# Both expert layers of a transformer block as three float32r products, their weights split into parts during the attention

**Trace summary.** One profiled execution on the slowest core, in us unless ns is written; L12 is line 12 of the kernel. 1 busy time (PEld: TensorE's weight loads), 2 busy tenths in 40 slices (PEclk: granted clock), 3 DMA queues, 4 the chain that ended last, 5 costly groups with the idle time before them and its releaser, 6 DMA issues.

```text
span 189.3 us, 2460 instructions; the slowest of 8 cores (186.2 to 189.3 us)
## 1 busy us (share of the span) xinstructions
PE 180.3 (95%) x782; PEld 135.2 (71%) x782; DVE 149.4 (79%) x313; ACT 107.8 (57%) x220; POOL 40.0 (21%) x66
## 2 busy tenths in 40 slices
PE   6979799999999999999999999999999989999993
PEld 3555658576888888867778788877876756786682
DVE  2548567979999978999998999999999878923231
ACT  3155877698686679446683476666557050453330
POOL 0112846600896000006830023000000001100000
PEclk9999999999999999999999999999999999999999
DMA  3998871006991000000000000000000000000000
GB/s 74 288 323 225 278 304 55 0 0 201 273 372 74 0 3 4 2 3 0 0 9 0 0 3 0 0 3 4 0 3 2 0 0 0 0 3 0 0 28 28
DMA packets 6284, 12.12 MB, mean 64 GB/s; under 512 B 2560, under 2 KB 4096, under 8 KB 6144
## 3 DMA queue, kind: packets, MB, share of 16 engines
q1 hardware_dynamic: 6272, 11.98, 20.2%
HBM read 11.66 MB, written 0.31 MB: 63 GB/s over the span
## 4 chain that ended last, share of the span: by engine, by line
PE 56%; DVE 24%; DMA 10%; SPq 4%; issue 4%; ACT 1%; DVEq 0%
PE pS L1047 12%; PE pO L1069 12%; PE pS L1012 10%; DMA wq_sb<-in_wq 8%; DVE plo L854 7%; DVE psums L864 6%; PE pO L1023 5%; DVE acc L717 4%; PE pY L956 3%; PE pX L978 2%; PE pY L978 1%; DVE z_turned L690 1%; DMA z_back<-sums 1%; SPq L302 1%; SPq L305 1%
## 5 line engine op out<-in xcount | busy, mean ns | idle before, releaser
L1047 PE MATMUL pS<-qT,kT 128*128 128x512 f32 x192 | 50.1, 397 | 0.0
L535 ACT ACTIVATE phi<-pS 128x1024 fp32r<-128x1024 f32 x32 | 33.1, 1034 | 29.3 <-PE pS L1047 29.1
L1047 PEld LDWEIGHTS pS<-qT,kT 128*128 128x128 f32 x192 | 35.8, 188 | 8.7 <-issue 1.0
L854 DVE TENSOR_TENSOR plo<-p,phi 128x1024 fp32r<-128x1024 f32 x32 | 39.0, 1220 | 2.2 <-ACT p L541 1.6
L1069 PE MATMUL pO<-phi,v 128*128 128x512 f32 x128 | 37.0, 411 | 0.0
L541 ACT ACTIVATE p<-pS 128x1024 f32<-128x1024 f32 x32 | 33.1, 1035 | 0.0
L864 DVE TENSOR_TENSOR psums<-psums,p 128x1024 f32<-128x1024 f32 x24 | 29.2, 1218 | 0.1
L1069 PEld LDWEIGHTS pO<-phi,v 128*128 128x128 f32 x128 | 23.9, 188 | 5.7 <-ACT phi L535 0.5
L363 POOL TENSOR_TENSOR root_y<-root_v,pool_c 128x2 f32<-128x2 f32 (+2 forms) x12 | 10.7, 898 | 76.5 <-DVE root_v L589 74.8
L1069 PE MATMUL pO<-plo,v 128*128 128x512 f32 x64 | 20.0, 394 | 0.3 <-DVE plo L854 0.3
L1012 PE MATMUL pS<-w_sb,hT 128*128 128x352 f32 x64 | 20.0, 460 | 0.0
(11 more groups left out here) (189 smaller groups left out, 247.3 us busy)
## 6 DMA issues: line engine op xcount, KB each, us to landing
w_sb<-in_w SPq DMA_DIRECT2D x4, 704.0 KB, 9.6
wq_sb<-in_wq SPq DMA_DIRECT2D x4, 512.0 KB, 12.7
wout_sb<-in_wout SPq DMA_DIRECT2D x4, 512.0 KB, 18.1
wmod_sb<-in_wmod SPq DMA_DIRECT2D x3, 512.0 KB, 12.7
w_sb<-in_w SPq DMA_DIRECT2D x1, 1408.0 KB, 14.2
x_rest<-in_x SPq DMA_DIRECT2D x3, 256.0 KB, 9.7
x_own<-in_x SPq DMA_DIRECT2D x1, 256.0 KB, 4.4
wkv_sb<-in_wkv SPq DMA_DIRECT2D x1, 256.0 KB, 6.7
```

What stands on the lines that cost most here:

```text
L535: nc.scalar.activation(phi[:, t % 3, :].rearrange("p (c n) -> p c n", c=CH), src, ACT.Exp, scale=16.0).then_inc(phi_ready, 1)
L854: nc.vector.tensor_tensor(plo[:, t % 2, :], p32[:, t % 3, :], phi[:, t % 3, :], ALU.subtract).then_inc(plo_ready, 1)
L1047: mm = pe.matmul(pS[t % 2][:, c, :], kT[:, a, j * P:(j + 1) * P], qT[:, g % 2, m, c * BANK:(c + 1) * BANK], start=(s == 0), stop=(s == 2))
```

**Timings so far.**

| what | value |
|---|---|
| time, median of 3 runs | 192.03 us (190.95 to 216.78) |
| profiled execution, its own time | 191.06 us |
| its span on the slowest core | 189.3 us |
| spans of the 8 cores | 186.2 to 189.3 us |
| granted TensorE clock, all cores | 0.998 to 1.000 |
| TensorE matmul busy | 180.3 us (95%) |
| TensorE weight load busy | 135.2 us (71%) |
| VectorE busy | 149.4 us (79%) |
| ScalarE busy | 107.8 us (57%) |
| GpSimd busy | 40.0 us (21%) |
| DMA | 12.12 MB, mean 64 GB/s |

**Reference program.**

```python
h = _layernorm(x) * (1 + ca) + sa
x = x + ga * attention(h)           # 2 x 1024 tokens, 256 channels, 16 query heads, 1 key/value head
h = _layernorm(x) * (1 + cb) + sb
logits = h @ router_w.T             # 8 experts
topk_vals, topk_idx = jax.lax.top_k(logits, 2)
topk_w = jax.nn.softmax(topk_vals, axis=-1)
gate, up = jnp.split(h @ w1[e].T, 2, axis=-1)      # for each chosen expert e: 256 -> 2 x 176
y = sum over chosen e of topk_w[e] * ((_silu(gate) * up) @ w2[e].T)   # 176 -> 256
x = x + gb * y
```

**Change tried.** Both expert layers are computed in three float32r products each (high x high, high x low, low x high) in place of one float32 product. The weights `w1` and `w2` are no longer loaded as float32 from SyncE. GpSimd issues a load that rounds them to float32r (the high part); ScalarE writes the negated high part into the place of the low part; a second load from GpSimd adds the full weight to it, so that weight minus high part stays there. `hT` and `aT` get high and low parts by one copy on ScalarE and one subtraction on VectorE. Buffers of earlier stages are laid over so that both parts fit. The order lists and the banks are drawn up anew for it; the excerpt gives the new lists, and leaves out the buffers and the semaphores.

```diff
-HALVED = ("kv", "kt", "qp", "qt")
+HALVED = ("kv", "kt", "qp", "qt", "at")
...
-POOL_ORDER = ["a0", "a1", "q00", "a2", "k0", "q01", "k1", "k2", "q10", "k3", "q11", "k4", "q20", "q21", "q30", "q31", "c0", "d0", "c1", "d1"]
-ROOTS = [name for name in POOL_ORDER if name[0] != "q"]
+POOL_ORDER = ["a0", "a1", "q00", "a2", "k0", "q01", "k1", "k2", "q10", "k3", "q11", "k4", "q20", "wh0", "wh1", "q21", "q30", "q31", "wh2", "wh3",
+              "c0", "d0", "wl0", "vh", "wl1", "vl", "wl2", "wl3", "c1", "d1"]
+ROOTS = [name for name in POOL_ORDER if name[0] in "akcd"]
...
-            "xt3", "qp11", "xt4", "vr3", "kv3", "qt00", "qt01", "kt0", "kv4", "qt10", "vr4", "mod1", "mod2", "kt1", "kt2", "kt3", "qt11"]
-PE_FIRST = []
-PE_MID = {1: ["qp21"], 8: ["qt20", "qt21"], 11: ["wo00", "wo01"], 12: ["wo02", "wo03"], 13: ["qp30"], 17: ["wo10", "wo11"], 18: ["wo12"],
-          19: ["qt30", "qt31"], 25: ["lg0", "wo20"], 27: ["wo21", "wo22"], 28: ["wo23"], 30: ["up0"]}
-PE_AT = {0: ["kt4", "qp20"], 14: ["qp31"], 18: ["wo13"], 24: ["ht0"],
-         32: ["z30", "z31", "wo30", "wo31", "wo32", "wo33", "up1", "up2", "at00", "up3", "at01", "down00", "ht1", "at02", "down01", "lg1", "up4", "down02", "up5", "up6", "at10", "up7", "at11", "down10", "at12", "down11", "down12"]}
+            "xt3", "qp11", "xt4", "vr3", "kv3", "qt00", "qt01", "kt0", "kv4", "qt10", "vr4", "mod1", "mod2", "kt1", "kt2", "kt3", "qt11", "qp20",
+            "kt4"]
+PE_FIRST = ["qp21"]
+PE_MID = {7: ["qt21"], 11: ["wo02", "wo03"], 14: ["qp30"], 17: ["wo10", "wo11"], 19: ["qt30"], 25: ["ht0", "lg0"], 26: ["wo21"],
+          27: ["wo22", "wo23"], 30: ["up0"]}
+PE_AT = {6: ["qt20"], 9: ["wo00", "wo01"], 14: ["qp31"], 17: ["wo12", "wo13"], 21: ["qt31"], 25: ["wo20"],
+         32: ["z30", "z31", "wo30", "wo31", "wo32", "wo33", "up1", "up2", "at00", "up3", "down00", "ht1", "lg1", "at01", "up4", "down01", "at02", "up5", "up6", "down02", "at10", "at11", "up7", "down10", "at12", "down11", "down12"]}
 
 ACT_START = ["gw", "xt0", "xt1", "xg0", "za2", "qp00", "xt2", "kv0", "qp01", "kv1", "xg1", "za3", "vh0", "kv2", "za4", "xt3", "qp10", "vh1", "xt4",
-             "kv3", "qt00", "qt01", "kt0", "qp11", "kv4", "qt10", "vh2", "vh3", "mod1", "mod2", "kt1", "kt2", "qt11", "kt3", "vh4"]
-ACT_MID = {3: ["qp21"], 9: ["oc0"], 10: ["qt21"], 20: ["qt30"], 25: ["ht0", "oc2"]}
-ACT_AT = {0: ["kt4"], 2: ["qp20"], 9: ["qt20"], 14: ["qp30"], 15: ["qp31"], 17: ["oc1"], 20: ["qt31"], 25: ["ex0"]}
-ACT_END = ["oc3", "silu0", "silu1", "silu2", "at00", "silu3", "at01", "ht1", "at02", "ex1", "silu4", "silu5", "silu6", "at10", "silu7", "at11",
-           "at12"]
+             "kv3", "qt00", "qt01", "kt0", "qp11", "kv4", "qt10", "vh2", "vh3", "mod1", "mod2", "kt1", "kt2", "qt11", "kt3", "vh4", "kt4"]
+ACT_MID = {9: ["oc0", "qt20", "qt21"], 22: ["qt31"], 25: ["ht0", "oc2"]}
+ACT_AT = {0: ["qp20", "qp21"], 7: ["wn0"], 10: ["wn1"], 15: ["qp30", "qp31"], 17: ["oc1"], 19: ["qt30", "wn2"], 25: ["wn3", "hh0", "ex0"], 27: ["vn"]}
+ACT_END = ["oc3", "silu0", "silu1", "silu2", "at00", "silu3", "ht1", "hh1", "at01", "ex1", "silu4", "silu5", "at02", "silu6", "at10", "at11",
+           "silu7", "at12"]
 
 DVE_START = ["zo0", "zo1", "cs", "st2", "me0", ">a1", "ws", "<a1", "st3", "vr0", "st4", "me1", ">a2", ">k0", "vr1", "<a2", "<k0", ">k1", "ks0",
              "vr2", "sr", "vl0", "qs00", ">k2", "<k1", "ks1", "qs01", "vl1", "<k2", "vr3", "ks2", ">k3", "qt00", "qs10", "kt0", "qt01", "<k3", "ks3",
-             "vr4", ">k4", "vl2", "vl3", "qs11", "<k4", "kt1", "ks4", "qt10", "qt11", "kt2", "kt3", "vl4", "kt4"]
-DVE_MID = {1: ["rows"], 6: ["qs21"], 9: ["qt20"], 10: ["wo00"], 11: ["wo02", "wo03"], 19: ["wo13", ">c0"], 20: ["x0", ">d0"], 25: ["lg0"],
-           27: ["wo23"]}
-DVE_AT = {3: ["qs20"], 8: ["s0"], 9: ["qt21", "y0"], 10: ["wo01"], 15: ["s1"], 16: ["qs30", "qs31"], 17: ["y1", "wo10", "wo11"], 18: ["wo12"],
-          19: ["qt30", "<c0"], 21: ["qt31", "<d0"], 23: ["m0", "s2"], 25: ["y2", "rw0", "wo20"], 26: ["wo21", "wo22"]}
-DVE_END = ["z30", "z31", "wo30", "wo31", "wo32", "wo33", "gated0", ">c1", "gated1", "<c1", "x1", ">d1", "gated2", "<d1", "m1", "gated3", "lg1",
-           "rw1", "gated4", "gated5", "gated6", "gated7", "out0", "out1"]
+             "vr4", ">k4", "vl2", "vl3", "qs11", "<k4", "kt1", "ks4", "qt10", "qt11", "kt2", "kt3", "vl4", "kt4", "rows"]
+DVE_MID = {9: ["y0", "wo00", "wo01"], 18: ["wo12", "wo13", ">c0"], 19: ["x0", ">d0"], 26: ["wo22"], 27: ["wo23"]}
+DVE_AT = {3: ["qs20"], 5: ["qs21"], 7: ["s0"], 8: ["qt20", "qt21"], 10: ["wo02", "wo03"], 15: ["s1"], 16: ["qs30", "qs31"],
+          17: ["y1", "wo10", "wo11"], 18: ["<c0"], 19: ["<d0", "qt30"], 21: ["qt31"], 23: ["m0", "s2"], 24: ["lg0"],
+          25: ["hl0", "y2", "rw0", "wo20", "wo21"]}
+DVE_END = ["z30", "z31", "wo30", "wo31", "gated0", "wo32", "wo33", ">c1", "gated1", "<c1", "x1", ">d1", "at00", "<d1", "m1", "gated2", "gated3",
+           "hl1", "lg1", "at01", "rw1", "gated4", "at02", "gated5", "gated6", "at11", "at10", "gated7", "at12", "out0", "out1"]
...
-            for job in ("xt4", "kt4", "mod1", "mod2"):
-                sp.wait_ge(ready(job), nth(job))
-            for i in range(4):
-                sp.dma_start(w1_sb[:, i, :, :, :].rearrange("p k e f -> p (k e f)"), w1[i, :, :]).then_inc(dma_w1[i], 16)
-            sp.dma_start(w2_sb[:, :, :].rearrange("p r f -> p (r f)"), w2).then_inc(dma_w2, 16)
...
+            def w1_piece(part, i):
+                return (w1_hi, w1_lo)[part][:, i, :, :, :].rearrange("p k e f -> p (k e f)")
+
+            def load_w1_high(i):
+                if i == 0:
+
+                    for job in ("xt4", "kt4", "kv4", "vr4", "mod1", "mod2"):
+                        pool.wait_ge(ready(job), nth(job))
+                pool.dma_start(w1_piece(HI, i), w1[i, :, :]).then_inc(dma_w1_hi[i], 16)
+
+            def load_w1_low(i):
+                pool.wait_ge(w1_negated, i + 1)
+                pool.dma_start(w1_piece(LO, i), w1[i, :, :], accum_op=ALU.add).then_inc(dma_w1_lo[i], 16)
+
+            def load_w2_high():
+                pool.wait_ge(ready("qt31"), nth("qt31"))
+                pool.dma_start(w2_hi[:, :, :].rearrange("p r f -> p (r f)"), w2).then_inc(dma_w2_hi, 16)
+
+            def load_w2_low():
+                pool.wait_ge(w2_negated, 1)
+                for a, b in ((0, 6), (6, RT)):
+                    pool.dma_start(w2_lo[:, a:b, :].rearrange("p r f -> p (r f)"), w2[:, a * D:b * D], accum_op=ALU.add).then_inc(dma_w2_lo, 16)
+
             for name in POOL_ORDER:
-                if name[0] == "q":
+                if name == "vh":
+                    load_w2_high()
+                elif name == "vl":
+                    load_w2_low()
+                elif name[:2] == "wh":
+                    load_w1_high(int(name[2]))
+                elif name[:2] == "wl":
+                    load_w1_low(int(name[2]))
+                elif name[0] == "q":
                     query_norm(int(name[1]), int(name[2]))
                 else:
                     power(name)
...
+            def negate_w1(i):
+
+                act_e.wait_ge(dma_w1_hi[i], 16)
+                nc.scalar.activation(w1_lo[:, i, :, :, :].rearrange("p k e f -> p (k e f)"),
+                                     w1_hi[:, i, :, :, :].rearrange("p k e f -> p (k e f)").bitcast(F32), ACT.Copy, scale=-1.0).then_inc(w1_negated, 1)
...
-                    whole(job, aT[:, r, :].rearrange("p r q -> p (r q)"))
+                    high_part(job, aT[:, r, :].rearrange("p r q -> p (r q)"))
...
+                elif job == "vn":
+                    act_e.wait_ge(dma_w2_hi, 16)
+                    act_e.wait_ge(z_stored, 16 * (GROUPS - 1))
+                    nc.scalar.activation(w2_lo[:, :, :].rearrange("p r f -> p (r f)"), w2_hi[:, :, :].rearrange("p r f -> p (r f)").bitcast(F32),
+                                         ACT.Copy, scale=-1.0).then_inc(w2_negated, 1)
+                elif job[:2] == "wn":
+                    negate_w1(int(job[2]))
+                elif job[:2] == "hh":
+                    t = int(job[2])
+                    act_e.wait_ge(free(f"ht{t}"), nth(f"ht{t}"))
+                    nc.scalar.copy(hT_hi[:, t, :, :].rearrange("p k q -> p (k q)"), hT[:, t, :, :].rearrange("p k q -> p (k q)")).then_inc(h_high, 1)
...
+                elif kind == "hl":
+                    t = int(n)
+                    dve.wait_ge(h_high, t + 1)
+                    nc.vector.tensor_tensor(hT_lo[:, t, :, :], hT[:, t, :, :], hT_hi[:, t, :, :], ALU.subtract).then_inc(h_low, 1)
+                elif kind == "at":
+                    r = slice(4 * int(n[1]), min(4 * int(n[1]) + 4, RT))
+                    low_part(job, aT_lo[:, r, :].rearrange("p r q -> p (r q)"), aT[:, r, :].rearrange("p r q -> p (r q)"))
...
-                pe.wait_ge(dma_w1[i], 16)
-                pe.wait_ge(free(f"ht{t}"), nth(f"ht{t}"))
+                pe.wait_ge(dma_w1_lo[i], 16)
+                pe.wait_ge(h_low, t + 1)
```

(51 more changed lines are left out.)

**Predicted.** From 144.8 us to the end the expert products on TensorE were taken to bound the kernel. Savings of 5.9 us less 1.5 and 1.0 given back made 3.4 us, so 188.6 us, range 184.8 to 194.5.

**Outcome.** The edit cost 1.7% of the run time.

The kernel became slower: a median of 195.15 us against 191.66 us for the kernel before on the same chip (four executions each), a ratio of 1.0171 with a 95% interval of 1.012 to 1.0223. It is slower beyond the noise; whether by more than 2% stays open. One execution of each kernel was clearly slower (200.08 and 216.78 us) and is left out of the ratio.

A forecast was written before the change was run, and what follows sets the result against it.

The forecast's parts named there:

- what the change costs in the attention: On ScalarE and GpSimd during the attention: negations do not fit ScalarE's slack within one tile, 1.5 us given back.
- the second token tile's chain: Layer norm, transpose and new high and low copy of hT come closer to ending last: 1.0 us given back.
- Cheaper up products: Expert-up jobs in the tail: 12 x 0.157 = 1.88 us each in place of 2.37, saving 3.9 us over 8.
- Cheaper down products: 22 expert-down products in the tail: 66 x 0.114 = 7.5 us in place of 9.5, saving 2.0 us.
- Saved on the path: Up and down savings in the TensorE-bound tail all lie on the path: 5.9 us.
- ScalarE's negations at 1.5 us: In the attention: four negations of 1.4 us and one of 2.8, too long for one tile's slack; 1.5 us given back.
- The rival named: Last three parts issued near 138 us, landing near 171, some 10 us late: about 198 us; slower by over 2% 0.19.

**Why the prediction was wrong.**

The forecast was 188.6 us with a range of 184.8 to 194.5; the kernel took 195.15. The main cause is one that the sum did not hold. Each of the first three groups of eight (token, head) columns sends its row sums out to HBM and reads them back turned, in four reads of 4 KB, before VectorE can scale that group's output. Two 704 KB weight loads, moved by the change from about 50 us to 97 us, run beside those reads in the second group. The last of the four took 6.71 us on the slowest core and 4.2 to 6.7 over all cores, against at most 2.3 before; VectorE and then TensorE stood still for it. With the two loads issued earlier, and nothing else changed, the kernel took 191.03 us in place of 195.15; with them issued after the read, and one ScalarE job moved three tiles later with them, it took 191.44 us; and the same two loads put late into the kernel before took that from 191.98 to 197.62 us.

- **The step that failed: what the change costs in the attention.** The sum charged 1.5 us for ScalarE's negations and 1.0 us for the second token tile's chain, and put the effect of the moved loads on the old kernel's small transfers at nothing, without a reason. By the mean of the cores the last read took 3.5 us longer than in the kernel with the loads issued after it (5.2 against 1.7 us), and tiles 16 to 31 took 57.2 against 53.3 us, 3.9 us more. The profile before pointed there: the DMA row was nearly empty from 70 us until the output, with bumps of 2 to 9 GB/s, and the chain of waits named the read back of the row sums with 2.28 us at 97.83 us.
- **Cheaper up products: right.** The prediction scaled the time of the attention's 512-column float32r products down to 352 columns and expected 1.88 us for twelve; measured were 1.92, against 2.37 for the four float32 ones. The Trainium skill, TensorE: Matmul & The Clock Gate, section "Wait — 56ns, not 53.3ns?", gives for back-to-back products at the full clock N / 2.4 + about 2.5 ns from start to start. For 352 columns that is 149 ns as an estimate; the trace has 160, 7% more.
- **Cheaper down products: nearly right.** Expected 1.37 us for twelve of 256 columns, measured 1.44 at best, and 21 in 2.51 us, 0.120 each. So 66 cost 7.9 us in place of 9.5, where 7.5 was forecast. Two groups of twelve took 1.66 and 1.67 us with a short stop ahead of them.
- **Saved on the path: too high.** The products save 0.45 x 8 + 1.6 = 5.2 us, not 5.9, and the tail got 3.4 us shorter. One microsecond of give-back was forecast, 1.8 came. Two waits of TensorE in the tail are new. It waits 0.6 us for the plain copy of the second tile's `hT` on ScalarE, a step that was there before: the new list puts the router's product right behind the transpose, where the old one had other products between. And it waits 0.3 us for the low part of `aT` on VectorE. The rest was not split.
- **ScalarE's negations at 1.5 us: not shown.** The prediction held that ScalarE has no room for the negation of 2816 columns within one tile. It took 2.61 us at 140.28, and TensorE's only wait from 139 to 146 us was 0.2 us, for VectorE's accumulation; so this step gets no support. From tile 16 to 31 the kernels without the late loads still need 53.3 us (issued later) and 54.1 us (issued earlier, with the smaller collision in the third group) against 52.0. The low part of `hT` on VectorE, the negations and the new order all sit in these 1.3 to 2.1 us; no run separates them.
- **The start: not in the forecast.** The new list puts two more jobs (`kt4` and `qp20`) ahead of the first scores. By the means of the cores tile 0 starts at 41.2 to 41.7 us in the four kernels with the new order, against 39.0 and 39.8 in the two with the old one. Half or more of it is won back by tile 16: 92.3 to 92.8 against 91.5 and 92.3. About 0.7 us stays, no more than the two kernels with the old order differ between themselves.
- **The rival named: did not happen.** The strongest way to the other side was that the last low parts are issued near 138 us and land at about 171 us, too late for TensorE, for 198 us. On the slowest core they were issued from 143.2 to 144.8 us and needed 16.0 us at most, so all had landed by 161 us, and TensorE waited for none in the tail. That the kernel came out slower, on that rival's side of the forecast, is no merit of it: other loads, 46 us earlier, delayed the row sums and not a weight.

With the two loads issued after the read the terms close: by the mean of the cores, against the kernel before, tail -3.4, tiles 16 to 31 +1.3, tiles 0 to 16 and the start +1.2, together -0.9 us, and the mean spans are 187.0 and 187.9. So even when it is placed well the change is worth 0.5 to 0.9 us (191.44 and 191.03 against 191.98 us), not the 3.4 us of the forecast.

Part of the loss is the clock, though less than four tiles alone suggest. On cores 2 and 4 of the changed kernel the last read took the same 4.74 us. Core 2 kept a clock of 1.00; core 4 fell to 0.57 on average between 106 and 110 us. Tiles 16 to 20 took 19.7 us on core 2 and 21.7 on core 4, but tiles 16 to 31 took 56.0 and 56.9, so at most 0.9 us of the 2.0 stayed. That is one pair of cores; no run takes the clock apart from the read. The worst core, core 0, had both the longest read, 6.71 us, and a fallen clock, and took 59.8.

**What to carry to other kernels.**

When a change moves a large load, list the small transfers that the old kernel has in that stretch and see who waits for them: a late 4 KB read on the chain shows in no engine's busy time (TensorE's was 180.3 us in both kernels) and still cost about 4 us. Issue bulk loads where no such round trip is open, either well ahead of it or behind an instruction that itself needs its result, as the root of the layer norm did here. Here nothing hid the delay: by the mean of the cores a read that took 3.5 us longer cost 3.9 us in the changed kernel, and one that took 3.3 us longer cost 4.0 us in the kernel before.

**What the runs showed of the hardware.**

- Large loads issued by GpSimd delay small reads issued by SyncE at about the same time. On core 0 of the changed kernel four reads of 4 KB were issued at 96.7, 97.0, 97.5 and 98.0 us and the loads from 97.39 us on; the reads landed 1.7, 2.3, 3.3 and 6.7 us after their issue. In all three kernels with the late loads the last read took longest, or as long as the one before it, on every core: 4.2 to 6.7 us, against 1.6 to 2.8 us in the kernels without. The Trainium skill, DMA: Bandwidth & Descriptors, section "Issuing engines are not separate DMA queues", says that DMAs started by ScalarE, SyncE or GpSimd run on the same 16 DMA engines and interleave; the three traces with late loads agree, with landings of 4.2 to 6.7 us. Whether the reads wait in these engines or in HBM, from which all eight cores load at this time, no run separates. A read can also take 2.8 us with the core's own DMA engines at rest (busy share 0.02 to 0.09), as on core 3 with the loads issued earlier.
- Core 0's TensorE stood for 4.26 us and then worked at a granted clock of 0.50 from 106 to 110 us and 0.71 on average from 110 to 114; four products of 256 columns took 2.05 us in place of 1.10. 0.50 is 1.2 GHz, 1.00 is 2.4 GHz. The two levels agree with the Trainium skill, TensorE: Matmul & The Clock Gate, section "Part 1: The HAM clock gate", which has 2.4 and 1.2 GHz. How long TensorE stood does not by itself tell which core loses its clock: core 1 stood 3.04 us and kept 1.00, while core 4 stood 2.44 us and fell to 0.57 from 106 to 110 us, though both had done about the same work from 102 to 106 us (1.47 and 1.56 us).
- Identical programs part by core at such a place: tiles 16 to 20 took 15.0 us on all eight cores before, and 19.2 to 24.5 us in the changed kernel. A time that is set by the slowest core takes the worst of them.
